# Up projections of a mixture of experts as three fp32r products instead of one fp32 product, with the weights split on chip one chunk at a time

## The chip, the cores and the metric

The kernel runs on one core of one Trainium2 chip. A core has five engines that run their own instruction streams and meet at semaphores: TensorE (PE; its weight loads are listed apart as PEld), VectorE (DVE), ScalarE (ACT), GpSimd (POOL) and SyncE (SP). DMA transfers are started from the queues of SP, ACT and POOL and move data on 16 DMA engines. The metric is the device time of one execution in microseconds (us); smaller is better.

## The reference, cut to what matters

The whole model is a token mixer, a recurrence, a mixture of experts, an attention layer and a quantised feed-forward layer. The change is in the mixture of experts, which computes for every one of 32·257 tokens (`D` = 256, `I` = 512, 8 experts of which 2 are chosen, and one shared expert):

```python
def swiglu(x):
    g = x[..., ::2]
    l = x[..., 1::2]
    g = jnp.minimum(g, LIMIT)
    l = jnp.clip(l, -LIMIT, LIMIT)
    return g * jax.nn.sigmoid(ALPHA * g) * (l + 1.0)
...
h = swiglu((xt @ ew1 + eb1) * (xt @ ew3 + eb3))
return (acc + ce[:, None] * (h @ ew2 + eb2), None)
...
shared = swiglu((xt @ sw1 + sb1) * (xt @ sw3 + sb3)) @ sw2 + sb2
return (routed + shared).reshape(b, s, d)
```

The two products with `ew1` and `ew3` are the up projections (256 to 1024 columns each), the one with `ew2` is the down projection (512 to 256).

## The kernel before, in words

Ahead of the experts, a routing stage has computed for each token its two experts and its two places in a sorted list. `experts` (L1048) then works on tiles of 256 tokens. There are 57 tiles: 17 of the shared expert, which take their tokens from `xn` in SBUF, and 40 of routed tokens, which are read from `xs` in DRAM. The order is written out in `all_tiles` (L1080): 4 shared tiles (lead), 8 times routed-routed-shared (mixed), 24 routed (plain), 5 shared (trail). Every engine runs through the same list with its own function `tile(before, t, after)`; the loops `Fori` hold the repeated parts.

A tile is computed in 4 chunks `h` of 128 hidden pairs. For each chunk:

- PE (`up`, L1215) multiplies 8 pieces of weights (128x128 fp32) with the transposed tokens `xT` (128x256) into one of two PSUM buffers `ps_up`. One `nc.tensor.matmul` of fp32 shows in the trace as two MATMUL records and two LDWEIGHTS records.
- ACT (`chunk`, L1259) adds the bias to the `w3` half and writes `x3`, and later takes the tanh of the gate.
- DVE (`chunk`, L1305) multiplies both halves (`gl`, L1311), clips them (`glc`, L1314 and L1315; the second one sets `half_gate`, which frees the PSUM buffer and `x3`), waits for the tanh, and forms `hT` (L1318, L1320).

`half_gate` is waited for by PE two chunks later and by ACT one chunk later. PE also does the down projection of the tile before (`down`, L1228, 8 products) and the four transposes of the tile after (`turn`, L1202). PE's order within a tile is up(0), down(before), up(1), turn(after), up(2), up(3). `copy_y` on DVE (L1322) takes the result of `down` out of PSUM; for routed tiles ACT then stores it to `ys` (`store`, L1271).

SP (`load`, L1153) fetches for each routed tile its tokens (`xrow`), all its weights and biases (`wt`, 2568 KB, two buffers) and `b2`. It starts once POOL has scattered all tokens to `xs` with 66 indirect DMAs (L1184). After the last routed tile is stored, POOL gathers the routed results back with 66 indirect DMAs (L1195), and DVE adds them to `H` in the trail (`add_routed`, L1336).

## Time and profile before

| | before |
|---|---|
| device time, median of 3 runs | 2596.22 us (2593.29 to 2609.27) |
| device time of the profiled execution | 2605.14 us |
| its span, first to last instruction | 2603.3 us |
| PE busy | 2227.9 us, 86% of the span |
| PEld (weight loads) busy | 1771.8 us, 68% |
| DVE busy | 1658.6 us, 64% |
| ACT busy | 879.7 us, 34% |
| POOL busy | 895.6 us, 34% |
| mean granted TensorE clock | 0.923 of 2.4 GHz |

Shares of busy time are means over stages with different limits; what matters here is the stretch from about 713 us to 1816 us, where the experts run. Records of matmuls overlap, since they are pipelined: their mean duration is longer than their distance, so the cost of one is read from the length of a run of them. A timeline row gives the start, the time covered, the engine, the line, what is written and read, the count, and in brackets how long the engine sat idle before and what ended that.

### The profile page before, as it was taken

What the parts mean: (1) busy time and instruction counts of PE and PEld (TensorE: products, weight loads), DVE (VectorE), ACT (ScalarE), POOL (GpSimd) and SP (SyncE); (2) the same over time, 40 slices, a digit from 0 to 9 for tenths busy, and PEclk for the clock granted to TensorE, in tenths of its full rate; (3) what the DMA queues carried; (4) which work ended last, traced back from release to release, by engine and by line L of the source; (5) the groups of instructions that cost most, each with busy time, mean ns of one, the idle gap of its engine ahead of it and who ended that gap; (6) DMA issues with size and microseconds to landing.
All of it is one profiled execution on the core that took longest, in us unless ns stands there. A gap on an engine that the chain in (4) does not pass through costs nothing. (4 is left out here: it accounts for less than half of the span.)

```text
span 2603.3 us, 37322 instructions
## 1 busy us (share of the span) xinstructions
PE 2227.9 (86%) x11830; PEld 1771.8 (68%) x11846; DVE 1658.6 (64%) x3950; ACT 879.7 (34%) x1679; POOL 895.6 (34%) x1213
## 2 busy tenths in 40 slices
PE   6967898885696999999999999996879999994776
PEld 4645676774585888888888888875766666652443
DVE  4875999995643555555555545566865566536997
ACT  1112333332231333333232323321113555434776
POOL 2555999983172000000000000055454433312554
PEclk9988999997598999999999999998986999986999
DMA  2113000001024332233345454422000000001000
GB/s 57 57 44 162 0 0 0 0 0 43 2 104 158 118 142 107 105 112 140 127 177 186 167 192 162 148 73 78 0 1 2 3 2 2 2 2 57 20 20 21
DMA packets 58727, 181.83 MB, mean 70 GB/s; under 512 B 9039, under 2 KB 45968, under 8 KB 52129
## 3 DMA queue, kind: packets, MB, share of 16 engines
q1 hardware_dynamic: 41504, 153.61, 16.3%
q0 software_dynamic: 6272, 16.85, 2.1%
q10 hardware_dynamic: 10880, 10.49, 1.1%
q8 instruction: 38, 0.62, 0.1%
q14 instruction: 33, 0.26, 0.0%
HBM read 147.02 MB, written 33.64 MB: 69 GB/s over the span
## 5 line engine op out<-in xcount | busy, mean ns | idle before, releaser
L1223 PE MATMUL ex_ps_up<-ex_xT,ex_wt 128*128 128x256 f32 x2560 | 572.9, 380 | 10.0 <-DMA ex_b<-experts_b_dram 10.0
L1223 PEld LDWEIGHTS ex_ps_up<-ex_xT,ex_wt 128*128 128x128 f32 x2560 | 481.5, 190 | 81.6 <-issue 17.0
L1195 POOL DMA_INDIRECT ex_routed<-ys_dram,place x66 | 65.9, 999 | 935.3 <-DMA ys_dram<-ex_yrow 915.5
L1311 DVE SCALAR_TENSOR_TENSOR ex_gl<-ex_ps_up,ex_wt,ex_x 128x256 f32<-128x256 f32 x320 | 140.0, 479 | 261.0 <-ACT ex_x L1264 261.0
L1223 PE MATMUL ex_ps_up<-ex_xT,shared_w 128*128 128x256 f32 x1088 | 246.8, 384 | 3.9 <-DVE ex_glc L1315 3.2
L1223 PEld LDWEIGHTS ex_ps_up<-ex_xT,shared_w 128*128 128x128 f32 x1088 | 208.3, 193 | 33.7 <-issue 4.3
L1264 ACT ACTIVATE ex_x<-ex_ps_up,ex_wt 128x256 f32<-128x256 f32 x320 | 134.4, 471 | 272.5 <-PE ex_ps_up L1223 272.5
L1269 ACT ACTIVATE ex_th<-ex_glc 128x256 f32<-128x256 f32 x228 | 95.0, 417 | 360.5 <-DVE ex_glc L1315 360.5
L1992 DVE CUSTOM_DVE_ANT_0 at_ps_s<-at_ps_s,at_later_key 128x258 f32<-128x258 f32 (+1 forms) x512 | 168.5, 387 | 47.1 <-PE at_ps_s L1834 45.8
L579 PE MATMUL rec_ps_sk<-rec_T,rec_ident 128*128 128x256 f32 (+1 forms) x512 | 139.1, 433 | 66.8 <-DVE rec_T L716 66.8
L517 POOL TENSOR_TENSOR rec_nrm<-rec_ss,rec_half 128x65 f32<-128x65 f32 x16 | 172.7, 10792 | 17.2 <-DVE rec_ss L700 17.2
L579 PEld LDWEIGHTS rec_ps_sk<-rec_T,rec_ident 128*128 128x128 f32 x512 | 107.8, 216 | 98.1 <-DVE rec_T L716 78.8
L1318 DVE SCALAR_TENSOR_TENSOR ex_gate<-ex_th,ex_glc 128x256 f32<-128x256 f32 x228 | 97.0, 425 | 110.1 <-ACT ex_th L1269 110.1
L1233 PE MATMUL ex_ps_y<-ex_wt,ex_hT 128*128 128x256 f32 x640 | 146.6, 382 | 5.1 <-DVE ex_hT L1320 5.1
L1311 DVE SCALAR_TENSOR_TENSOR ex_gl<-ex_ps_up,shared_w,ex_x 128x256 f32<-128x256 f32 x136 | 59.4, 478 | 127.6 <-ACT ex_x L1264 127.6
L1233 PEld LDWEIGHTS ex_ps_y<-ex_wt,ex_hT 128*128 128x128 f32 x640 | 119.4, 190 | 28.7 <-DVE ex_hT L1320 12.5
L1955 ACT ACTIVATE at_pT<-at_ps_st 128x768 f32<-128x768 f32 x128 | 103.8, 811 | 100.0 <-PE at_ps_st L1868 100.0
L1737 POOL CAST at_pad<-qkv 128x128 fp32r (+1 forms) x256 | 64.3, 295 | 196.4 <-PE at_ps_n L1820 196.4
L579 PE MATMUL rec_ps_sq<-rec_Tq,rec_ident 128*128 128x256 f32 (+1 forms) x512 | 117.1, 383 | 2.7 <-ACT rec_th L642 2.7
L1937 ACT ACTIVATE at_qkT<-at_ps_n 128x512 fp32r<-128x512 f32 x128 | 76.3, 596 | 98.9 <-PE at_ps_n L1820 98.8
L579 PEld LDWEIGHTS rec_ps_sq<-rec_Tq,rec_ident 128*128 128x128 f32 x512 | 96.2, 190 | 17.1 <-DVE rec_Tq L737 3.1
L1320 DVE SCALAR_TENSOR_TENSOR ex_hT<-ex_glc,ex_gate 128x256 f32<-128x256 f32 x228 | 96.8, 425 | 7.8
(290 smaller groups left out, 4376.9 us busy)
## 6 DMA issues: line engine op xcount, KB each, us to landing
ex_wt<-experts_dram SPq DMA_DIRECT2D x40, 2568.0 KB, 9.3
xs_dram<-rec_zero_rows SPq DMA_DIRECT2D x10, 1024.0 KB, 12.2
ex_xrow<-xs_dram SPq DMA_DIRECT2D x40, 256.0 KB, 3.0
ys_dram<-ex_yrow ACTq DMA_DIRECT2D x40, 256.0 KB, 3.0
ex_b<-experts_b_dram SPq DMA_DIRECT2D x41, 128.0 KB, 3.1
tok_xa<-tok_x_dram SPq DMA_DIRECT2D x16, 260.0 KB
tok_xr<-tok_xr_dram SPq DMA_DIRECT2D x16, 256.0 KB, 2.8
out_dram<-ff_res SPq DMA_DIRECT2D x32, 128.0 KB, 1.7
```

Source lines behind the costliest of these rows:

```text
L517: norm_steps.then_wait(nc.gpsimd.tensor_tensor(nrm[:, :], ss[:, :], half[:, :], ALU.pow), (consts, 6))
L579: last = nc.tensor.matmul(out[:, 0:(hi - lo) * BW], ident[:, :], product[:, j, lo:hi, :], start=j == 0, stop=j == BW - 1)
L1223: last = nc.tensor.matmul(ps_up[h % 2][:, w, k, :], w13[t.w][:, c, w, k, h * P:(h + 1) * P], xT[t.b][:, c, :], start=c == 0, stop=c == 1)
L1233: last = nc.tensor.matmul(ps_y[:, s, :], hT[t.b][:, h, s * P:(s + 1) * P], w2[t.w][:, h, :], start=h == 0, stop=h == CH - 1)
L1264: last = nc.scalar.activation(x3[:, k, :], ps_up[h % 2][:, 1, k, :], ACT.Identity, bias=b13[t.w][:, h, 1, k:k + 1])
L1269: nc.scalar.activation(th[:, :], glc[:, 0, :], ACT.Tanh, scale=1.702).then_inc(th_done, 1)
L1311: last = nc.vector.scalar_tensor_tensor(gl[:, k, :], ps_up[h % 2][:, 0, k, :], b13[t.w][:, h, 0, k:k + 1], x3[:, k, :], ALU.add, ALU.mult)
L1318: tail_steps.then_wait(nc.vector.scalar_tensor_tensor(gate[:, :], th[:, :], 1.0, glc[:, 0, :], ALU.add, ALU.mult))
L1320: nc.vector.scalar_tensor_tensor(hT[t.b][:, h, :], glc[:, 1, :], 1.0, gate[:, :], ALU.add, ALU.mult).then_inc(h_done, 1)
L1937: nc.scalar.activation(qkT[jb][:, r, :].rearrange("p (a t) -> p a t", a=2)[:, :, 0:2 * P], ps_n[:, :, :, :].rearrange("p a s t -> p a (s t ...
L1955: nc.scalar.activation(pT[r % 4][:, :, :], ps_st[:, :, 0:3 * P], ACT.Exp, scale=QK).then_inc(exp_done, 1)
L1992: last = nc.vector.tensor_tensor_reduce(ps_s[:, hh, lo:hi], ps_s[:, hh, lo:hi], later_key[:, KCOL - (hi - lo):KCOL], 1.0, -3e38, ALU.add, ...
```

## The change: what it does

Each fp32 up product becomes three products of the type fp32r: with weights and tokens each split in a high part (the value copied to fp32r) and a low part (value minus high part), it sums high·high, high·low and low·high. The split of the weights is made on chip. The first 4096 columns of `shared_w` become a staging buffer of four quarters, one for each chunk; the host orders the weights by chunk. SP loads each quarter of a routed expert by itself, when the split of the same quarter of the routed tile before is done. ACT copies the quarter to `high`, DVE subtracts to get `low`; there is one such pair of buffers for the routed experts and one for the shared one, whose split is made once at the start. Beside chunk 0 of a routed tile its own last quarter is split, beside chunks 1, 2 and 3 the quarters 0, 1 and 2 of the tile after it. The tokens are split as well (`split_x`). PE's order becomes up(0), up(1), down(before), turn(after), up(2), up(3). `copy_y` moves on DVE to just ahead of chunk 2, followed by `split_x`. `yrow` has one buffer instead of two, `routed` lies in `xn`, and POOL waits ahead of the gathers also for `x_taken`.

```diff
+    def splits_beside(t, h, after):
+
+        of, part = (t, 3) if h == 0 else (after, h - 1)
+        return [(of, part)] if of and not of.shared else []
+
     CH = I // P
     W13 = 2 * 2 * 2 * I
+
+    def quarter(h):
+        return slice(h * W13 // CH, (h + 1) * W13 // CH)
+
...
-        wt = [m.sb(f"wt{u}", [P, EXPERT_COLS]) for u in range(2)] + [shared_w]
-        w13 = [w[:, 0:W13].rearrange("p (c w g i) -> p c w g i", c=2, w=2, g=2) for w in wt]
-        w2 = [w[:, W13:W13 + CH * D].rearrange("p (h d) -> p h d", h=CH) for w in wt]
-        b13 = [w[:, W13 + CH * D:EXPERT_COLS].rearrange("p (h w g) -> p h w g", h=CH, w=2) for w in wt]
+        staged = shared_w[:, 0:W13]
+        parts = [[m.sb(f"{part}{kind}", [P, W13], F32R) for kind in ("routed", "shared")] for part in ("high", "low")]
+        w13 = [[w[:, :].rearrange("p (h c w g i) -> p h c w g i", h=CH, c=2, w=2, g=2) for w in part]
+               for part in parts]
+        wt = [m.sb(f"wt{u}", [P, EXPERT_COLS - W13]) for u in range(2)] + [shared_w[:, W13:EXPERT_COLS]]
+        w2 = [w[:, 0:CH * D].rearrange("p (h d) -> p h d", h=CH) for w in wt]
+        b13 = [w[:, CH * D:EXPERT_COLS - W13].rearrange("p (h w g) -> p h w g", h=CH, w=2) for w in wt]
...
-        xT = [m.sb(f"xT{b}", [P, 2, MT]) for b in range(2)]
+        xT = [[m.sb(f"xT{part}{b}", [P, 2, MT], F32R) for b in range(2)] for part in ("high", "low")]
...
-        gate = m.sb("gate", [P, MT])
         hT = [m.sb(f"hT{b}", [P, CH, MT]) for b in range(2)]
-        yrow = [m.sb(f"yrow{b}", [P, 2, D]) for b in range(2)]
-        routed = m.sb("routed", [P, RING, 2, D])
+        yrow = m.sb("yrow", [P, 2, D])
+        routed = xn[:, 0:2 * RING, :].rearrange("p (r k) d -> p r k d", k=2)
...
+                expert = args["experts"][bass.ds(e, 1)].rearrange("o p n -> (o p) n")
+                for h in range(CH):
+                    sp.wait_ge(low_done, CH * t.row + h + 1)
+                    sp.dma_start(staged[:, quarter(h)], expert[:, quarter(h)]).then_inc(staged_in[h], 16)
                 if not first:
                     sp.wait_ge(down_done, t.n - t.gap + 1)
-                sp.dma_start(wt[t.w][:, :], args["experts"][bass.ds(e, 1)].rearrange("o p n -> (o p) n"))\
-                    .then_inc(w_in[t.w], 16)
+                sp.dma_start(wt[t.w][:, :], expert[:, W13:EXPERT_COLS]).then_inc(w2_in[t.w], 16)
...
-            for b in range(2):
-                pool.wait_ge(y_out[b], 16 * (GROUPS + 1))
+            pool.wait_ge(x_taken, LEAD + MIXED)
+            pool.wait_ge(y_out, 16 * (ROUTED + 1))
...
                 if h == 0:
-                    if not t.shared:
-                        pe.wait_ge(w_in[t.w], 32 * t.g + 32)
-                    pe.wait_ge(xT_copied, t.n + 1)
+                    pe.wait_ge(x_low, t.n + 1)
+                if not t.shared or first:
+                    pe.wait_ge(low_done, CH * t.split + h + 1)
                 if not first:
                     pe.wait_ge(half_gate, 4 * t.n + h - 1)
                 for w in range(2):
                     for k in range(2):
                         for c in range(2):
-                            last = nc.tensor.matmul(ps_up[h % 2][:, w, k, :],
-                                                    w13[t.w][:, c, w, k, h * P:(h + 1) * P], xT[t.b][:, c, :],
-                                                    start=c == 0, stop=c == 1)
+                            for part, x_part in ((0, 0), (0, 1), (1, 0)):
+                                last = nc.tensor.matmul(ps_up[h % 2][:, w, k, :], w13[part][t.kind][:, h, c, w, k, :],
+                                                        xT[x_part][t.b][:, c, :], start=c == 0 and part == x_part,
+                                                        stop=c == 1 and part == 1)
...
             def tile(before, t, after):
                 up(t, 0, before is None)
+                up(t, 1, before is None)
                 if before:
                     down(before)
-                up(t, 1, before is None)
                 if after:
                     turn(after)
...
+            def split(t, h):
+                if not t.shared:
+                    act.wait_ge(staged_in[h], 16 * t.row + 16)
+                nc.scalar.activation(parts[0][t.kind][:, quarter(h)], staged[:, quarter(h)], ACT.Copy)\
+                    .then_inc(high_done, 1)
+
+            def chunk(t, h, first, splits):
                 q = 4 * t.n + h
+                if h == 0 and not t.shared:
+                    act.wait_ge(w2_in[t.w], 32 * t.g + 32)
                 act.wait_ge(up_done, q + 1)
...
+                for of, part in splits:
+                    split(of, part)
...
+            act.sem_inc(y_out, 16)
             take(lead(0))
             copy(lead(0))
+            for h in range(CH):
+                split(lead(0), h)
...
+            def split(t, h):
+                dve.wait_ge(high_done, CH * t.split + h + 1)
+                nc.vector.tensor_tensor(parts[1][t.kind][:, quarter(h)], staged[:, quarter(h)],
+                                        parts[0][t.kind][:, quarter(h)].bitcast(F32), ALU.subtract)\
+                    .then_inc(low_done, 1)
+
+            def split_x(t):
+                dve.wait_ge(x_high, t.n + 1)
+                nc.vector.tensor_tensor(xT[1][t.b][:, :, :], ps_xT[:, :, :], xT[0][t.b][:, :, :].bitcast(F32),
+                                        ALU.subtract).then_inc(x_low, 1)
+
+            def chunk(t, h, splits):
...
+                for of, part in splits:
+                    split(of, part)
                 dve.wait_ge(th_done, q + 1)
-                tail_steps.then_wait(nc.vector.scalar_tensor_tensor(gate[:, :], th[:, :], 1.0, glc[:, 0, :],
+                tail_steps.then_wait(nc.vector.scalar_tensor_tensor(th[:, :], th[:, :], 1.0, glc[:, 0, :],
                                                                     ALU.add, ALU.mult))
...
-                    dve.wait_ge(y_out[t.b], 16 * t.g + 16)
-                    nc.vector.tensor_tensor(yrow[t.b][:, :, :], ps_y[:, :, :], over(b2[t.w][:, :], 1, 2), ALU.add)\
+                    dve.wait_ge(y_out, 16 * t.row + 16)
+                    nc.vector.tensor_tensor(yrow[:, :, :], ps_y[:, :, :], over(b2[t.w][:, :], 1, 2), ALU.add)\
...
-                    chunk(t, h)
-                    if h == 1 and before:
-                        copy_y(before)
+                    if h == 2:
+                        if before:
+                            copy_y(before)
+                        if after:
+                            split_x(after)
+                    chunk(t, h, splits_beside(t, h, after))
...
+            split_x(lead(0))
+            for h in range(CH):
+                split(lead(0), h)
...
+    w13 = w13.reshape(E + 1, P, 2, 2, 2, I // P, P).transpose(0, 1, 5, 2, 3, 4, 6)
```

On PE, in the loop of plain tiles, from the first up product of a tile to the transposes of the next, as it was before (`ex_ps_up` is an up product, `ex_ps_y` the down projection, `ex_ps_xT` the transposes; ISA and REGISTER_ALU rows are waits and their arithmetic):

```order
L1223 MATMUL ex_ps_up<-ex_xT,ex_wt 128x256 x8
L1229 ISA
L1230 REGISTER_ALU
L1233 MATMUL ex_ps_y<-ex_wt,ex_hT 128x256 x8
L1223 MATMUL ex_ps_up<-ex_xT,ex_wt 128x256 x8
L1206 ISA
L1209 MATMUL ex_ps_xT<-ex_ident,ex_xrow 128x128 x4
```

And the same place now, from the last three products of up(1) to the first three of up(2):

```order
L1244 MATMUL ex_ps_up<-ex_xThigh,ex_highrouted 128x256
L1244 MATMUL ex_ps_up<-ex_xTlow,ex_highrouted 128x256
L1244 MATMUL ex_ps_up<-ex_xThigh,ex_lowrouted 128x256
L1250 ISA
L1251 REGISTER_ALU
L1254 MATMUL ex_ps_y<-ex_wt,ex_hT 128x256 x8
L1226 ISA
L1229 MATMUL ex_ps_xT<-ex_ident,ex_xrow 128x128 x4
L1237 REGISTER_ALU
L1239 REGISTER_ALU
L1244 MATMUL ex_ps_up<-ex_xThigh,ex_highrouted 128x256
```

The down projection has moved behind the second chunk, next to the transposes, and a chunk of up products has 24 rows where it had 8.

On DVE, chunk 1 of a plain tile and what follows it, before:

```order
L1311 SCALAR_TENSOR_TENSOR ex_gl<-ex_ps_up,ex_wt,ex_x 128x256 x2
L1314 TENSOR_SCALAR ex_glc<-ex_gl 128x256
L1315 TENSOR_SCALAR ex_glc<-ex_gl 128x256
L1318 SCALAR_TENSOR_TENSOR ex_gate<-ex_th,ex_glc 128x256
L1320 SCALAR_TENSOR_TENSOR ex_hT<-ex_glc,ex_gate 128x256
L1324 ISA
L1326 ISA
L1327 TENSOR_TENSOR ex_yrow<-ex_ps_y,ex_b 128x512
```

And now:

```order
L1354 SCALAR_TENSOR_TENSOR ex_gl<-ex_ps_up,ex_wt,ex_x 128x256 x2
L1357 TENSOR_SCALAR ex_glc<-ex_gl 128x256
L1358 TENSOR_SCALAR ex_glc<-ex_gl 128x256
L1338 ISA
L1339 TENSOR_TENSOR ex_lowrouted<-shared_w,ex_highrouted 128x1024
L1363 SCALAR_TENSOR_TENSOR ex_th<-ex_th,ex_glc 128x256
L1365 SCALAR_TENSOR_TENSOR ex_hT<-ex_glc,ex_th 128x256
L1369 ISA
L1371 ISA
L1372 TENSOR_TENSOR ex_yrow<-ex_ps_y,ex_b 128x512
L1344 REGISTER_ALU
L1345 TENSOR_TENSOR ex_xTlow<-ex_ps_xT,ex_xThigh 128x512
```

Each chunk of a plain tile has gained a subtraction of 128x1024 between `half_gate` and the tail, and the tile one of 128x512 behind `copy_y`. ACT has gained a copy of 128x1024 in each such chunk, between `x3` and the tanh.

On SP, the loads of one plain tile were one DMA each of `xrow`, `wt` (128x5136) and `b2`; now there are four of 128x1024 between `xrow` and a `wt` of 128x1040, each behind its own wait for `low_done`.

## Rows read from the trace of the kernel before

**Rows 1.** Windows: busy us (count) of PE, PEld, DVE, ACT, POOL; clock; DMA; GB/s.

```profile
800.00:820.00 20.00, 16.34 (x64) 13.80 (x65) 5.92 (x17) 4.37 (x10) 0.00 (x0) 0.78 0.79 303
1400.00:1600.00 200.00, 195.54 (x917) 168.61 (x916) 102.89 (x272) 59.39 (x140) 0.00 (x0) 1.00 0.49 178
```

**Rows 2.** Groups by line, 830 to 1690 us: busy us, mean ns | idle before.

```profile
L1223 PE MATMUL ex_ps_up<-ex_xT,ex_wt 128*128 128x256 f32 x2488 | 557.1, 380 | 10.0 <-DMA ex_b<-experts_b_dram 10.0
...
L1318 DVE SCALAR_TENSOR_TENSOR ex_gate<-ex_th,ex_glc 128x256 f32<-128x256 f32 x188 | 80.0, 425 | 90.8 <-ACT ex_th L1269 90.8
...
L1334 DVE TENSOR_TENSOR H<-H,ex_b 128x512 f32 (+1 forms) x8 | 5.5, 691 | 0.3
```

**Rows 3.** Timeline of a plain tile, from its transposes on.

```profile
1317.77 0.60 PE L1209 MATMUL ex_ps_xT<-ex_ident,ex_xrow 128*128 128x128 f32 x4
1317.97 0.84 ACT L1264 ACTIVATE ex_x<-ex_ps_up,ex_wt 128x256 f32<-128x256 f32 x2 [4.18 <-PE ex_ps_up L1223]
...
1318.20 7.07 PE L1223 MATMUL ex_ps_up<-ex_xT,ex_wt 128*128 128x256 f32 x32
1318.84 0.88 DVE L1311 SCALAR_TENSOR_TENSOR ex_gl<-ex_ps_up,ex_wt,ex_x 128x256 f32<-128x256 f32 x2 [4.14 <-ACT ex_x L1264]
...
1319.96 0.29 DVE L1315 TENSOR_SCALAR ex_glc<-ex_gl 128x256 f32<-128x256 f32 x1
...
1320.73 0.42 DVE L1318 SCALAR_TENSOR_TENSOR ex_gate<-ex_th,ex_glc 128x256 f32<-128x256 f32 x1 [0.48 <-ACT ex_th L1269]
1321.19 0.42 DVE L1320 SCALAR_TENSOR_TENSOR ex_hT<-ex_glc,ex_gate 128x256 f32<-128x256 f32 x1
...
1329.40 3.62 PE L1233 MATMUL ex_ps_y<-ex_wt,ex_hT 128*128 128x256 f32 x16
```

**Rows 4.** Timeline: the transposes in the second routed tile and in the first trail tile.

```profile
824.38 0.60 PE L1209 MATMUL ex_ps_xT<-ex_ident,ex_xrow 128*128 128x128 f32 x4
...
1704.65 0.60 PE L1209 MATMUL ex_ps_xT<-ex_ident,ex_xrow 128*128 128x128 f32 x4
```

**Rows 5.** Queries of single lines: count, ns min/median/max (fp32r: L1851, L1862).

```profile
L1851 PE MATMUL at_ps_m<-at_qkT,at_class_k x128: 274/279/415, 1977.9 to 2321.9; 128*16 128x256 f32 x128
...
L1862 PEld LDWEIGHTS at_ps_st<-at_qkT x256: 182/187/332, 1979.7 to 2342.3; 64*128 64x128 f32 x128
...
L1209 PE MATMUL ex_ps_xT<-ex_ident,ex_xrow x228: 272/273/472, 714.2 to 1769.4; 128*128 128x128 f32 x114
```

**Rows 6.** Timeline of attention: eight fp32r products of L1851, and a chain of loads.

```profile
2049.43 1.10 PE L1851 MATMUL at_ps_m<-at_qkT,at_class_k 128*16 128x256 f32 x8
...
2052.52 0.19 PEld L1832 LDWEIGHTS at_ps_s<-at_qkT 48*128 48x128 f32 x2 [0.17 <-issue]
...
2052.86 0.19 PEld L1865 LDWEIGHTS at_ps_st<-at_qkT 64*128 64x128 f32 x2
```

**Rows 7.** Groups by line, ACT, whole span: busy us, mean ns | idle before.

```profile
L1955 ACT ACTIVATE at_pT<-at_ps_st 128x768 f32<-128x768 f32 x128 | 103.8, 811 | 100.0 <-PE at_ps_st L1868 100.0
...
L1937 ACT ACTIVATE at_qkT<-at_ps_n 128x512 fp32r<-128x512 f32 x128 | 76.3, 596 | 98.9 <-PE at_ps_n L1820 98.8
```

**Rows 8.** Timeline: the last scatter DMA, and the transposes of the first routed tile.

```profile
797.69 0.84 POOL L1184 DMA_INDIRECT xs_dram<-xn,place  x1 [0.30 <-issue]
...
803.38 1.11 PE L1209 MATMUL ex_ps_xT<-ex_ident,ex_xrow 128*128 128x128 f32 x4 [23.19 <-DMA ex_xrow<-xs_dram]
```

**Rows 9.** Timeline: last routed store, last gather, last addition.

```profile
1711.07 0.38 ACTq L1273 DMA_DIRECT2D ys_dram<-ex_yrow  x1
...
1798.85 0.93 POOL L1195 DMA_INDIRECT ex_routed<-ys_dram,place  x1 [0.30 <-issue]
...
1814.78 0.47 DVE L1344 SCALAR_TENSOR_TENSOR H<-ex_routed,share,H 16x256 f32<-16x256 f32 x1
```

**Rows 10.** DMA issues of the experts: count, KB each, median us to landing.

```profile
ex_wt<-experts_dram SPq DMA_DIRECT2D x40, 2568.0 KB, 9.3
...
ex_xrow<-xs_dram SPq DMA_DIRECT2D x40, 256.0 KB, 3.0
```

More of the change, by code:

```diff
@@ L1044, in __init__ @@
         self.w = 2 if self.shared else u
+        self.kind = int(self.shared)
         self.row = None if self.shared else 2 * g + u
+        self.split = 0 if self.shared else self.row + 1
 def experts(nc, H, xn, xs, ys, place, share, whose, shared_w, args):
@@ L1127, in experts @@
         shared_b2_in = m.sem("shared_b2_in")
-        w_in = [m.sem(f"w_in{u}") for u in range(2)]
+        staged_in = [m.sem(f"staged_in{h}") for h in range(CH)]
+        w2_in = [m.sem(f"w2_in{u}") for u in range(2)]
+        high_done = m.sem("high_done")
+        low_done = m.sem("low_done")
         x_in = [m.sem(f"x_in{b}") for b in range(2)]
@@ L1131, in experts @@
         xT_done = m.sem("xT_done")
-        xT_copied = m.sem("xT_copied")
+        x_high = m.sem("x_high")
+        x_low = m.sem("x_low")
         up_done = m.sem("up_done")
@@ L1139, in experts @@
         y_copied = m.sem("y_copied")
-        y_out = [m.sem(f"y_out{b}") for b in range(2)]
+        y_out = m.sem("y_out")
         gathered = [m.sem(f"gathered{s}") for s in range(RING)]
@@ L1255, in copy @@
                 act.wait_ge(xT_done, t.n + 1)
-                nc.scalar.activation(xT[t.b][:, :, :], ps_xT[:, :, :], ACT.Copy).then_inc(xT_copied, 1)
-            def chunk(t, h, first):
+                nc.scalar.activation(xT[0][t.b][:, :, :], ps_xT[:, :, :], ACT.Copy).then_inc(x_high, 1)
+            def split(t, h):
[4 more added lines that the diff above has]
+            def chunk(t, h, first, splits):
                 q = 4 * t.n + h
+                if h == 0 and not t.shared:
+                    act.wait_ge(w2_in[t.w], 32 * t.g + 32)
                 act.wait_ge(up_done, q + 1)
@@ L1281, in tile @@
                 for h in range(CH):
-                    chunk(t, h, before is None and h == 0)
+                    chunk(t, h, before is None and h == 0, splits_beside(t, h, after))
                     if h == 0 and after and after.shared:
@@ L1303, in _ @@
             dve.wait_ge(shared_b2_in, 16)
-            def chunk(t, h):
+            def split(t, h):
[8 more added lines that the diff above has]
+            def chunk(t, h, splits):
                 q = 4 * t.n + h
```

10 lines of the change are left out of this document (4 added, 6 removed).

## The prediction

> **What bounds the kernel now.** I read the windows first, to see which engine is full where the change acts. In the middle of the experts PE is busy for 195.54 of 200 us at the full clock (1.00), DVE for 102.89, ACT for 59.39, and the DMA engines for 0.49 of the time [rows 1]. So there PE sets the pace. The groups by line say with what: 2488 records of up products of routed tiles alone cover 557.1 us, and the idle time ahead of them is 10.0 us in all [rows 2]. The timeline of one tile gives the prices. A run of 32 records covers 7.07 us; one record lasts 0.38, so their distance is (7.07 - 0.38) / 31 = 0.216 us [rows 2, 3]. A chunk is 16 records, 3.45 us, and so is a down projection; four transposes take the 0.43 us from 1317.77 to 1318.20 [rows 3]. Four chunks, one down and one turn are 17.7 us. The measured period is (1704.65 - 824.38) / 48 = 18.34 us from the transposes in the second routed tile to those in the first trail tile, 48 tiles later [rows 4]; the other 0.6 us are hand-overs and loop ends.
>
> At the two ends of the stage something else rules. The first routed tile has its transposes at 803.38, after PE has idled 23.19 us for tokens that POOL was still scattering [rows 8]. After the last routed store at 1711.07 the gathers run on POOL until 1799.78, and the last addition ends at 1815.25 [rows 9].
>
> **The up products.** Removed are 16 fp32 records per chunk, 3.45 us. Added are 24 fp32r products. The trace of before has fp32r products in the attention stage, and each is one record: eight of 256 columns, with small weights of 16 columns, cover 1.10 us, so their distance is (1.10 - 0.279) / 7 = 0.117 us [rows 5, 6]. That is little more than half the distance of fp32 records, at the same number of columns. With 128 columns of weights a load is reported with 0.187 us [rows 5]. In the chain of attention four pairs of such loads follow each other (two more lie between the rows shown) from 2052.52 to 2052.86, a distance of 0.113 us [rows 6]: a load starts before the one ahead of it is through. These loads are of 48 or 64 rows, ours have 128. I take 0.115 us, between the two rows, so 24 × 0.115 = 2.76 us per chunk. Lower end: the 0.109 us between transposes, whose loads are of the full array ((0.60 - 0.273) / 3, [rows 3, 5]). Upper end: 0.187 us, if loads of 128 rows follow one another only when the one before is complete.
>
> The Trainium skill, in "TensorE: Matmul & The Clock Gate", under Part 3, "The mechanism", says that a weight load overlaps matmuls in flight only when it targets other rows of the array. By it each of our products would pay its load and its matmul one after the other, an estimate of 0.187 + 0.108 = 0.295 us (0.108 being half an fp32 record) and a tile of 32 us. The trace does not agree: by the windows PEld is at work for 168.61 and PE for 195.54 of the same 200 us [rows 1], so loads do run under matmuls of the same rows of the array.
>
> **DVE.** Added per chunk with a split: one subtraction of 1024 columns. A subtraction has two tensor operands like the addition of 512 columns at 0.691 us; operations on 256 columns take 0.425 [rows 2]. That is 1.04 ns per column, so 0.691 + 512 × 0.00104 = 1.22 us (not below 0.69, the price of half of it, and not above 1.38, twice that). A chunk's DVE work was 1.41 us from the start of `gl` (1318.84) to `half_gate` (1320.25) and 0.88 us for the two tail operations (1320.73 to 1321.61) [rows 3]. Now it is 1.41 + 1.22 + 0.88 = 3.51 us, four times 14.0, with `copy_y` (unchanged, some 0.69) and `split_x` (0.69, the 512-column row) 15.4 us per tile. PE's own sum is 4 × 2.76 + 3.45 + 0.43 = 14.9 us. So both are nearly full, and the order decides.
>
> **ACT.** The copy of 1024 columns: 0.811 us at 768 columns and 0.596 at 512 (this one to fp32r) [rows 7] give 0.811 + 0.215 = 1.03 us. It follows `x3` while DVE does `gl` and `glc`, which take 1.41 us, so it is done 0.4 us before DVE wants it: nothing. Were that cover gone, each chunk would pay up to 1.03 us.
>
> **One turn of the new cycle.** Start at `half_gate` of chunk 3 of the tile before, which PE's up(1) waits for. PE: up(1) 2.76, down 3.45, turn 0.43, up(2) 2.76 plus 0.16 until its last record has ended: 9.56. ACT's `x3` and DVE to `half_gate` of chunk 2: 1317.97 to 1320.25, 2.28 [rows 3]: 11.84. DVE: split 1.22, tail 0.88, then `gl` and `glc` of chunk 3, whose `x3` is ready by then, 1.41: 15.35. Five hand-overs of some 0.07 us (the gaps of 0.03 to 0.1 us between engines in these rows) make it 15.7 us. The copy and split of the tokens, `copy_y` and chunks 0 and 1 lie beside this chain. Against 18.34 us the tile gains 2.64 us, 48 tiles 126.7 us. Moving down behind up(1) costs nothing by itself: its `hT` is then 2.76 us older, and what is later by it is `copy_y`, ahead of chunk 2, where DVE waits for up(2) anyway.
>
> **Transfers.** A routed tile moves 2568 KB of weights, 256 in, 256 out and 128 of `b2`: 3208 KB in 15.7 us, 210 GB/s. 303 GB/s were reached from 800 to 820 us, and 178 are moved now without being asked for more [rows 1]. Each quarter has its own wait on SP, but it may be fetched right after its last split, or a chunk later where SP still waits for the loads ahead, and is wanted some three chunks on, 11 us; its landing lies between 3.0 us (256 KB) and 9.3 us (2568 KB) [rows 10], by its size of 512 KB near the lower end. Five more issues per tile on SP's queue lie ahead of nothing urgent. I take nothing; the wait of PE for `b2` (10.0 us in all, [rows 2]) moves to ACT and I count no gain for it.
>
> **The ends.** The first up product waits some 2.3 us longer, for ACT's copy (1.03) and DVE's subtraction (1.22) of the first quarter, and the lead tiles are then faster; neither counts, since PE waits for the scatter in any case [rows 8]. In the restart the first quarter lands behind `xrow` while up(2) and up(3) of the lead tile run: nothing, ±3 us. In the trail the gathers are POOL's and stay: from the store to the end of the last one 88.7 us of 104.2 [rows 9]. With landing and the last additions at most 12 us can go; I take 5.
>
> **Sum.** 126.7 + 5 = 132 us off the profiled execution's 2605.14 us; that one lies 8.9 us above the median of the runs shown, 2596.22, so the forecast for a median is 2464 us.
>
> **Rivals.** *Loads in line (slower).* If a load of 128 rows must be complete before the next starts, products are 0.187 us apart, PE needs 96 × 0.187 + 3.9 = 21.8 us per tile, 3.5 more than now: 48 × 3.5 + 10 for the ends, 2775 us. The change turns to a loss from (18.34 - 3.9) / 96 = 0.150 us per product. For it: the reported 0.187. Against it: the chain at 0.113 and the transposes at 0.109. Chance 0.10. The Trainium skill's rule of Part 3 is the extreme of this case, some 3260 us; as the windows speak against it, it has 0.01 of that 0.10.
> *DVE behind (smaller gain).* If hand-overs or the split make DVE wait in every chunk, 0.2 to 0.5 us each, the tile takes 16.6 to 18 us: 2510 to 2575 us, middle 2545. For it: DVE's 15.4 us are all in order on one queue, and it would have six waits per chunk. Chance 0.10.
> *Weights late (no change).* If DMA moves no more than the 178 GB/s of now, a tile lasts 18.3 us and the time stays near 2590 us. Against it: 303 GB/s in a burst. Chance 0.04.
> *Faster still.* At 0.109 us and with DVE fully hidden a tile takes 14.5 to 14.9 us: 2400 to 2425 us. Chance 0.02.
> That fp32r products would run as several passes is excluded by the 128 records of 128 calls [rows 5].
>
> **Numbers.** The forecast, a tile of 14.9 to 16.6 us, spans 2425 to 2510 us and has 0.74. Up to 2550 us it takes in about half of *DVE behind*, which makes 0.79, near 8 in 10; the likely case alone is 2425 to 2510. About 1% (26 us) is what a measurement of this kernel can tell from no change. Faster by more: 0.74 + 0.10 + 0.02 = 0.86; same 0.04; slower 0.10.
>
> **What will show it.** Up products 0.11 to 0.12 us apart in a chunk (0.19 would be the first rival); transposes of consecutive plain tiles 15.7 us apart; the subtraction at 1.2 us and the copy at 1.0; DVE busy some 90% between 900 and 1550 us and idle mostly for `x3` once per tile; PE idle mainly for `glc`; ACT hardly waiting for the staged quarters. It would be wrong if the loads do not overlap, if the granted clock falls below 1.00 with the new short waits of PE, or if the quarters land late.

## The result and the profile after

| | before | after |
|---|---|---|
| device time, median | 2594.76 us (2591.83 to 2609.27, 4 runs) | 2454.26 us (2447.07 to 2468.86, 4 runs) |
| span of the profiled execution | 2603.3 us | 2451.3 us |
| PE / PEld busy | 2227.9 / 1771.8 us | 2079.2 / 1732.0 us |
| DVE / ACT busy | 1658.6 / 879.7 us | 1858.2 / 1030.6 us |
| mean granted clock | 0.923 | 0.922 |

The ratio is 0.9457, with a 95% interval of 0.9428 to 0.9486. The forecast was 2464 us.

Where the 152.0 us between the two profiled spans come from, by the rows that answer [rows 4, 8, 9] (the 48 tiles end with the transposes made in the first trail tile):

| stretch | before | after | gained |
|---|---|---|---|
| up to the transposes of the second routed tile | 824.38 | 823.82 | 0.6 |
| the 48 tiles behind them | 880.27 | 743.47 | 136.8 |
| from there to the end of the last addition | 110.60 | 102.19 | 8.4 |
| the stages behind the experts, unchanged | 788.05 | 781.82 | 6.2 |

The last 6.2 us are not put down to the change: the code there is the same. Between the medians the gain is 140.5 us.

Windows of after (columns as in [rows 1]):

```profile
800.00:820.00 20.00, 13.84 (x97) 13.50 (x98) 11.00 (x22) 7.82 (x14) 0.15 (x1) 0.77 0.67 222
1000.00:1200.00 200.00, 199.88 (x1502) 192.25 (x1501) 168.61 (x378) 106.95 (x208) 0.00 (x0) 1.00 0.47 146
1200.00:1400.00 200.00, 199.84 (x1494) 191.51 (x1493) 181.44 (x388) 118.27 (x218) 0.00 (x0) 1.00 0.69 210
```

PE shows 99.9% busy at the full clock, DVE 84% among the mixed tiles and 91% among the plain ones; 210 GB/s are moved without PE or ACT waiting for a transfer. That reads like a kernel that is bound by PE alone. The timelines say otherwise. Transposes on PE, for the first routed tile, then for consecutive tiles (the third of these rows is for a shared tile), and 48 tiles after the second row:

```profile
805.05 1.11 PE L1229 MATMUL ex_ps_xT<-ex_ident,ex_xrow 128*128 128x128 f32 x4 [31.67 <-DMA ex_xrow<-xs_dram]
823.82 0.60 PE L1229 MATMUL ex_ps_xT<-ex_ident,ex_xrow 128*128 128x128 f32 x4
839.36 0.60 PE L1229 MATMUL ex_ps_xT<-ex_ident,ex_xrow 128*128 128x128 f32 x4
854.64 0.60 PE L1229 MATMUL ex_ps_xT<-ex_ident,ex_xrow 128*128 128x128 f32 x4
...
1567.29 0.60 PE L1229 MATMUL ex_ps_xT<-ex_ident,ex_xrow 128*128 128x128 f32 x4
```

There are two periods: 15.54 us where the next tile is routed, and 15.28 us behind the transposes of a shared tile, where no split lies beside chunk 2. The mean over the 48 tiles is 15.49. One turn of a plain tile, by engine (a product of L1244 is one row; of PE only those around the two waits stand here):

```profile
1312.20 0.29 DVE L1358 TENSOR_SCALAR ex_glc<-ex_gl 128x256 f32<-128x256 f32 x1
1312.35 0.28 PE L1244 MATMUL ex_ps_up<-ex_xThigh,ex_lowrouted 128*128 128x256 f32 x1
1312.64 0.36 PE L1244 MATMUL ex_ps_up<-ex_xThigh,ex_highrouted 128*128 128x256 f32 x1
...
1315.57 3.62 PE L1254 MATMUL ex_ps_y<-ex_wt,ex_hT 128*128 128x256 f32 x16
...
1319.02 0.60 PE L1229 MATMUL ex_ps_xT<-ex_ident,ex_xrow 128*128 128x128 f32 x4
1319.38 0.36 PE L1244 MATMUL ex_ps_up<-ex_xThigh,ex_highrouted 128*128 128x256 f32 x1
...
1322.50 0.84 ACT L1293 ACTIVATE ex_x<-ex_ps_up,ex_wt 128x256 f32<-128x256 f32 x2 [2.25 <-PE ex_ps_up L1244]
1323.37 0.88 DVE L1354 SCALAR_TENSOR_TENSOR ex_gl<-ex_ps_up,ex_wt,ex_x 128x256 f32<-128x256 f32 x2 [1.08 <-ACT ex_x L1293]
1324.49 0.28 DVE L1358 TENSOR_SCALAR ex_glc<-ex_gl 128x256 f32<-128x256 f32 x1
1324.70 1.22 DVE L1339 TENSOR_TENSOR ex_lowrouted<-shared_w,ex_highrouted 128x1024 fp32r<-128x1024 f32 x1
1326.62 0.87 DVE L1354 SCALAR_TENSOR_TENSOR ex_gl<-ex_ps_up,ex_wt,ex_x 128x256 f32<-128x256 f32 x2
1327.74 0.29 DVE L1358 TENSOR_SCALAR ex_glc<-ex_gl 128x256 f32<-128x256 f32 x1
1327.88 0.28 PE L1244 MATMUL ex_ps_up<-ex_xThigh,ex_lowrouted 128*128 128x256 f32 x1
1328.17 0.36 PE L1244 MATMUL ex_ps_up<-ex_xThigh,ex_highrouted 128*128 128x256 f32 x1
```

The last product of up(0) starts at 1312.35, and `half_gate` of chunk 3 is set by the clip that ends at 1312.49. Only then, at 1312.64, does the first product of up(1) start: 0.29 us after the product ahead of it instead of 0.118. PE waits here, and no idle time shows, because the record of the product ahead is 0.28 us long. From 1312.49 the turn can be followed to the next one: 0.15 to the first product, 2.93 to down, 3.45 to the transposes, 0.36, then 3.12 to ACT's `x3`, 2.27 to the end of the clip of chunk 2 (1324.77), 3.26 to that of chunk 3 (1328.03). The sum is 15.54 us, the period. PE's own stream is not far below it: the tiles in which PE does not wait here take 15.28 us.

### The profile page after: what moved, and what is told of

The parts are those of the page before. It is cut to its first block and busy times, and to the rows that moved or that the text cites. A ratio compares the mean times of both kernels' runs of the same rounds, so it can differ in the third digit from the quotient of the medians.

```text
span 2451.3 us, 42371 instructions
## 1 busy us (share of the span) xinstructions
PE 2079.2 (85%) x13670; PEld 1732.0 (71%) x13670; DVE 1858.2 (76%) x4171; ACT 1030.6 (42%) x1843; POOL 896.3 (37%) x1213
## 5 line engine op out<-in xcount | busy, mean ns | idle before, releaser
L1244 PE MATMUL ex_ps_up<-ex_xThigh,ex_highrouted 128*128 128x256 f32 x1280 | 366.5, 286 | 1.6 <-DVE ex_glc L1358 1.1
L1244 PE MATMUL ex_ps_up<-ex_xThigh,ex_lowrouted 128*128 128x256 f32 x1280 | 360.3, 281 | 0.0
L1244 PE MATMUL ex_ps_up<-ex_xTlow,ex_highrouted 128*128 128x256 f32 x1280 | 360.1, 281 | 0.0
L1244 PEld LDWEIGHTS ex_ps_up<-ex_xThigh,ex_highrouted 128*128 128x128 f32 x1280 | 240.9, 188 | 8.9 <-issue 8.9
L1244 PEld LDWEIGHTS ex_ps_up<-ex_xTlow,ex_highrouted 128*128 128x128 f32 x1280 | 241.1, 188 | 0.0
L1244 PEld LDWEIGHTS ex_ps_up<-ex_xThigh,ex_lowrouted 128*128 128x128 f32 x1280 | 240.9, 188 | 0.0
L1339 DVE TENSOR_TENSOR ex_lowrouted<-shared_w,ex_highrouted 128x1024 fp32r<-128x1024 f32 x160 | 194.8, 1218 | 36.6 <-ACT ex_highrouted L1282 36.6
L1282 ACT ACTIVATE ex_highrouted<-shared_w 128x1024 fp32r<-128x1024 f32 x160 | 169.1, 1057 | 36.9 <-DMA shared_w<-experts_dram 36.9
L517 POOL TENSOR_TENSOR rec_nrm<-rec_ss,rec_half 128x65 f32<-128x65 f32 x16 | 172.6, 10789 | 17.2 <-DVE rec_ss L700 17.2
L1244 PE MATMUL ex_ps_up<-ex_xThigh,ex_highshared 128*128 128x256 f32 x544 | 159.7, 293 | 15.3 <-DVE ex_glc L1358 12.2
L1244 PE MATMUL ex_ps_up<-ex_xTlow,ex_highshared 128*128 128x256 f32 x544 | 156.7, 288 | 0.0
L1244 PE MATMUL ex_ps_up<-ex_xThigh,ex_lowshared 128*128 128x256 f32 x544 | 156.7, 288 | 0.0
```

What stands on the lines that cost most here:

```text
L517: norm_steps.then_wait(nc.gpsimd.tensor_tensor(nrm[:, :], ss[:, :], half[:, :], ALU.pow), (consts, 6))
L1244: last = nc.tensor.matmul(ps_up[h % 2][:, w, k, :], w13[part][t.kind][:, h, c, w, k, :], xT[x_part][t.b][:, c, :], start=c == 0 and part = ...
L1282: nc.scalar.activation(parts[0][t.kind][:, quarter(h)], staged[:, quarter(h)], ACT.Copy)\
L1339: nc.vector.tensor_tensor(parts[1][t.kind][:, quarter(h)], staged[:, quarter(h)], parts[0][t.kind][:, quarter(h)].bitcast(F32), ALU.subtract)\
```

## The experiments

Each is an edit of one of the two kernels; `...` in a diff marks lines left out. Ratios are to the kernel before, with their 95% intervals; the changed kernel has 0.9457.

| run | edit | median us | ratio |
|---|---|---|---|
| e1 | after, down ahead of up(1) | 2653.74 | 1.0235 (1.0191 to 1.0278) |
| e2 | before, down behind up(1) | 2661.74 | 1.0278 (1.0230 to 1.0326) |
| e3 | after, one more subtraction beside chunk 2 | 2499.88 | 0.9621 (0.9604 to 0.9638) |
| e4 | after, low parts of weights on POOL | 2645.44 | 1.0183 (1.0149 to 1.0218) |
| e5 | after, quarter 1 split ahead of chunk 2 | 2450.17 | 0.9429 (0.9401 to 0.9457) |
| e6 | after, six leading tiles | 2425.60 | 0.9338 (0.9321 to 0.9355) |
| e7 | e5 and e6 | 2422.96 | 0.9331 (0.9319 to 0.9343) |
| e8 | after, fewer waits on PE | 2440.24 (one run) | |
| e9 | e2, weights loaded in two pieces | 2557.86 | 0.9846 (0.9827 to 0.9865) |
| e10 | after, half the columns in most products | 2434.07 (one run) | |
| e11 | e7 and e8 | 2420.29 | 0.9305 (0.9284 to 0.9326) |
| e12 | e4 with `gl` in PSUM | 2497.83 | 0.9620 (0.9597 to 0.9642) |

**Which bound: PE's stream or the turn through DVE?** e3 adds work to DVE at the one place where the turn passes it.

```diff
-            def split(t, h):
+            def split(t, h, twice=False):
...
+                if twice:
+                    nc.vector.tensor_tensor(spare[:, :], staged[:, quarter(h)],
+                                            parts[0][t.kind][:, quarter(h)].bitcast(F32), ALU.subtract)
...
-                    split(of, part)
+                    split(of, part, twice=h == 2)
```

> The changed kernel with a second subtraction of 128x1024 (result thrown away) on DVE beside chunk 2 of the tile ahead of a routed one, at the place where the predicted turn goes through DVE. Theory A (PE sets the pace; DVE waits 1.26 us per tile for x3 and has that much room): it costs 0 to 15 us: 2454 to 2469 us. Theory B (the turn through DVE sets the pace): 1.14 us in each of 40 tiles, 46 us: 2500 us.

It cost 45.6 us, 1.14 in each of 40 tiles, and the 15.54 us became 16.67, while the 15.28 us stayed. Theory B, the recorded turn, holds; theory A falls. DVE's wait for `x3` is as long as before, and PE now shows the wait that had been covered (timeline of one tile; waits of PE from 1250 to 1550 us: total, times, longest):

```profile
1318.19 0.88 DVE L1358 SCALAR_TENSOR_TENSOR ex_gl<-ex_ps_up,ex_wt,ex_x 128x256 f32<-128x256 f32 x2 [1.17 <-ACT ex_x L1294]
```

```profile
PE ex_ps_up L1245 <- DVE ex_glc L1362: 20.7, 18, 1.2
```

So an engine that idles 1.2 us per tile had no room at all behind `half_gate` of chunk 2. e5 moves one of the four splits into that idle gap, on ACT (the copy) and on DVE (the subtraction).

```diff
-        return [(of, part)] if of and not of.shared else []
+        return [(of, part)] if of and not of.shared and h != 2 else []
...
                         copy(after)
+                        if not after.shared:
+                            split(after, 1)
...
                             split_x(after)
+                            if not after.shared:
+                                split(after, 1)
```

> The changed kernel with one of the four splits of a tile moved: quarter 1 is split ahead of chunk 2, in the gap in which DVE waits for x3, instead of behind half_gate of chunk 2. Nothing is added or left out. Theory B (the turn half_gate of chunk 3, up(1), down, turn, up(2), x3, chunk 2, split, tail, chunk 3 sets the pace of routed tiles): the turn loses 1.1 us and falls under PE's own sum; tiles ahead of a routed tile take 15.3 us like those ahead of a shared one, instead of 15.54, and 39 times 0.25 us make some 10 us: 2444 us (2438 to 2450). Theory A (PE's stream with its extra waits on low_done sets the pace): the tile stays at 15.54 us and the time at 2454 us.

The tiles fell to 15.28 and 15.38 us in turn (some mixed ones 15.5 to 15.8); the 48 tiles took 737.33 us instead of 743.47. That is theory B again. The forecast of 10 us was too high: 6.1 came of it, and the first routed tile took 21.17 us instead of 18.77. DVE has no gap there, as it starts late on the first quarter: the second subtraction delays chunk 2, PE waits 1.98 us for `glc` instead of 0.94, and behind that wait its products come 0.21 us apart for some 3 us. The medians, 4 us apart, do not tell the two kernels from each other. In the trace the split fills the gap (DVE, timeline):

```profile
1306.55 1.21 DVE L1341 TENSOR_TENSOR ex_lowrouted<-shared_w,ex_highrouted 128x1024 fp32r<-128x1024 f32 x1
1307.88 0.88 DVE L1356 SCALAR_TENSOR_TENSOR ex_gl<-ex_ps_up,ex_wt,ex_x 128x256 f32<-128x256 f32 x2
```

e8 asked for the share of the waits themselves:

```diff
-                if h == 0:
-                    pe.wait_ge(x_low, t.n + 1)
-                if not t.shared or first:
+                if first:
+                    if h == 0:
+                        pe.wait_ge(x_low, t.n + 1)
                     pe.wait_ge(low_done, CH * t.split + h + 1)
```

> The changed kernel, in which PE no longer waits for low_done and x_low of later tiles (half_gate, which it waits for as well, is set behind them on the same queue of DVE). Theory A (the waits themselves, one more per chunk of a routed tile, make the 0.25 us between 15.54 and 15.28): tiles of 15.28 us throughout, some 10 us faster. Theory B (the turn through DVE): tiles ahead of routed ones stay at 15.5 us.

The tiles ahead of a routed one took 15.46 to 15.51 us: 0.05 of the 0.26 us hang on the waits, the rest on the turn. The lower time of that one run is no evidence, as the 48 tiles account for 2 us of it.

**What the move of down is worth.** e1 undoes it in the changed kernel, as shown here; e2 makes it in the kernel before, by the reverse of these lines.

```diff
                 up(t, 0, before is None)
-                up(t, 1, before is None)
                 if before:
                     down(before)
+                up(t, 1, before is None)
```

> The changed kernel with one line moved back: PE does the down projection ahead of the second chunk again, everything else stays. Theory A (PE's own stream of products sets the pace of a tile, and the down projection has to lie where its input is ready): the last hT of a tile is written some 4.9 us after the end of its up(3), up(0) of the next tile covers only 2.8 of it, so PE stands still some 2 us in front of down, the tile goes from 15.5 to about 17.2 us, and 50 tiles cost some 80 us: 2535 us (2500 to 2570). Theory B (as the prediction had it: the move costs and brings nothing by itself, a turn through half_gate, up(1), up(2) and DVE sets the pace): with down out of that turn the tile gets no longer, 2454 us or up to 20 us less.

> The kernel before with that one line of the change alone: fp32 up products, and the down projection behind the second chunk. Theory A: in fp32 up(0) lasts 3.45 us and hT is ready 3.7 us after up(3), so PE had waited only 5.1 us in all for hT; the move brings 0 to 5 us: 2590 us (2580 to 2600). Theory B: the same, 2595 us. A difference of more than 15 us either way would speak against both.

Both were far off. In e1 the wait for `hT` is there with its 2.0 us, but in most tiles PE also waits 0.7 to 1.5 us for `half_gate` ahead of up(1), which was not expected. Tiles of 17.2 us are there too, every third one in the mixed part; in these the wait for `hT` is 1.0 to 1.3 us. Most others take 19 to 21 us. Timeline of down in a tile of 17.2 and in one of 21.0 us, and windows of the second (as in [rows 1]):

```profile
1263.83 3.72 PE L1254 MATMUL ex_ps_y<-ex_wt,ex_hT 128*128 128x256 f32 x16 [1.25 <-DVE ex_hT L1365]
...
1303.40 5.41 PE L1254 MATMUL ex_ps_y<-ex_wt,ex_hT 128*128 128x256 f32 x16 [2.00 <-DVE ex_hT L1365]
```

```profile
1302.00:1304.00 2.00, 0.60 (x2) 0.51 (x3) 1.97 (x5) 1.54 (x3) 0.00 (x0) 0.86 0.45 119
1304.00:1306.00 2.00, 2.00 (x6) 1.65 (x5) 1.97 (x5) 0.42 (x1) 0.00 (x0) 0.50 0.71 236
1306.00:1308.00 2.00, 2.00 (x9) 1.64 (x9) 0.56 (x2) 0.00 (x0) 0.00 (x0) 0.78 0.43 90
1308.00:1310.00 2.00, 2.00 (x16) 1.92 (x15) 0.00 (x0) 0.00 (x0) 0.00 (x0) 1.00 0.58 189
```

After the wait the granted clock is 0.50 (1.2 of 2.4 GHz) for some 3.4 us, and down takes 5.41 us instead of 3.72. Of the 48 tiles 39 have a wait of 2.0 to 2.15 us for `hT`; in 33 of them down takes 5.4 us, in the other 6 it takes 3.72. A plain tile takes 20.3 us in the first case and 18.6 in the second, so the fallen clock costs 1.7 of the 4.8 us above 15.5, and the two waits most of the rest. In e3 PE waited up to 1.2 us per tile and the clock stayed at 1.00.

In e2 the mixed tiles do go faster, from 18.26 to 17.70 us: what PE had lost in each was the wait of down for `hT`, most of it covered by a record, as in this row of the kernel before (timeline):

```profile
1054.85 3.72 PE L1233 MATMUL ex_ps_y<-ex_wt,ex_hT 128*128 128x256 f32 x16 [0.28 <-DVE ex_hT L1320]
```

But the plain tiles took 20.4 to 24.3 us. The load of the weights waits until down has released the buffer, down is now later, and the 2568 KB land too late (the row names `b2`, which is queued right behind them); the clock falls after that wait as well (timeline and window of e2):

```profile
1327.32 9.79 PE L1223 MATMUL ex_ps_up<-ex_xT,ex_wt 128*128 128x256 f32 x32 [3.68 <-DMA ex_b<-experts_b_dram]
```

```profile
1326.00:1330.00 4.00, 2.68 (x6) 2.19 (x7) 0.85 (x2) 0.41 (x1) 0.00 (x0) 0.50 0.29 102
```

e9 tests this: the same move, but only the columns that down reads, and the biases beside them, still wait for it. PE still waits for all loads of the tile.

```diff
+                expert = args["experts"][bass.ds(e, 1)].rearrange("o p n -> (o p) n")
+                if not first:
+                    sp.wait_ge(up_done, 4 * (t.n - t.gap) + 4)
+                sp.dma_start(wt[t.w][:, 0:W13], expert[:, 0:W13]).then_inc(w_in[t.w], 16)
                 if not first:
                     sp.wait_ge(down_done, t.n - t.gap + 1)
-                sp.dma_start(wt[t.w][:, :], args["experts"][bass.ds(e, 1)].rearrange("o p n -> (o p) n"))\
-                    .then_inc(w_in[t.w], 16)
+                sp.dma_start(wt[t.w][:, W13:EXPERT_COLS], expert[:, W13:EXPERT_COLS]).then_inc(w_in[t.w], 16)
...
-                        pe.wait_ge(w_in[t.w], 32 * t.g + 32)
+                        pe.wait_ge(w_in[t.w], 48 * t.g + 48)
```

> The kernel before (fp32 up products) with the down projection behind the second chunk, and with the weights of a routed expert loaded in two pieces: the 4096 columns of the up projections as soon as the up products of the tile that used the buffer are done, the 1040 columns of the down projection and the biases when its down projection is done. Theory W (the move is worth 0.55 us per tile, but makes the load of 2568 KB start later and land some 3.7 us too late in the plain tiles): with the early load all tiles take 17.7 us: 2597 - 50 x 0.6 = 2567 us (2558 to 2575). The rival (the transfers themselves are too slow, or something else in the plain tiles waits): 2600 us and more, PE waiting for a DMA as before.

All 48 tiles take 17.70 to 17.71 us (849.88 in all), PE is full at 1.00, and the time is 41 us below that of the kernel before (2599.19 us beside this run). The transposes at both ends of the 48 tiles, and a window:

```profile
827.09 0.60 PE L1212 MATMUL ex_ps_xT<-ex_ident,ex_xrow 128*128 128x128 f32 x4
...
1676.97 0.60 PE L1212 MATMUL ex_ps_xT<-ex_ident,ex_xrow 128*128 128x128 f32 x4
```

```profile
1400.00:1600.00 200.00, 200.00 (x950) 176.11 (x949) 107.51 (x284) 64.08 (x149) 0.00 (x0) 1.00 0.54 187
```

So with fp32 products the order, together with the early load, is worth 30.4 of the 136.8 us in the 48 tiles; the other 106.4 come with the rest of the change, the fp32r products. The shares hold in this sequence only: with fp32r products the order is worth 199 us (e1), and without it those products lose. The trail, 100.4 us in e9 and 110.6 before, gains by the order too.

**What limits a product.** e10 halves the columns that pass in five of six products, not the loads; the second half of the tokens is left out of these products:

```diff
+                                cols = slice(0, MT if c == 0 and part == x_part else MT // 2)
-                                last = nc.tensor.matmul(ps_up[h % 2][:, w, k, :], w13[part][t.kind][:, h, c, w, k, :],
-                                                        xT[x_part][t.b][:, c, :], start=c == 0 and part == x_part,
+                                last = nc.tensor.matmul(ps_up[h % 2][:, w, k, cols], w13[part][t.kind][:, h, c, w, k, :],
+                                                        xT[x_part][t.b][:, c, cols], start=c == 0 and part == x_part,
```

> The changed kernel in which five of six up products move 128 tokens instead of 256; the second half of the tokens is left out of them. Weight loads stay as they are. If the passing of the columns sets the 0.118 us between products, the five come 0.06 us apart; if the load of 128 columns of weights sets it, they stay at some 0.11 us. Only the distance inside a chunk counts here; the tile as a whole is then set by DVE at some 13 to 15 us.

Products of 128 columns, one by one on PE, and a load of PEld among them:

```profile
1303.33 0.22 PE L1245 MATMUL ex_ps_up<-ex_xTlow,ex_highrouted 128*128 128x128 f32 x1
1303.39 0.27 PE L1245 MATMUL ex_ps_up<-ex_xThigh,ex_lowrouted 128*128 128x128 f32 x1
1303.50 0.27 PE L1245 MATMUL ex_ps_up<-ex_xThigh,ex_highrouted 128*128 128x128 f32 x1
1303.61 0.28 PE L1245 MATMUL ex_ps_up<-ex_xTlow,ex_highrouted 128*128 128x128 f32 x1
```

```profile
1303.55 0.19 PEld L1245 LDWEIGHTS ex_ps_up<-ex_xTlow,ex_highrouted 128*128 128x128 f32 x1
```

They stay 0.11 us apart. The first two rows stand behind a product of 256 columns that has held them up, and are only 0.06 apart: 128 columns do not need the 0.11, the stream of loads sets it. For 256 columns this leaves two limits side by side. Loads alone allow 0.113 us; products of 256 columns with a load of only 16 columns are 0.117 us apart [rows 5, 6]. Which of the two sets the 0.118 of the change is not shown. (The Trainium skill, "TensorE: Matmul & The Clock Gate", section "LDWEIGHTS (loading the stationary operand)", gives the number of columns divided by 1.2 in ns for a load, an estimate of 107 ns for ours. The distance of 0.113 us agrees roughly, the reported 0.19 us does not.)

**A place for DVE's work.** e4 gives the subtractions to POOL, which is idle there.

```diff
+            def split(t, h):
+                pool.wait_ge(high_done, CH * t.split + h + 1)
+                nc.gpsimd.tensor_tensor(parts[1][t.kind][:, quarter(h)], staged[:, quarter(h)],
+                                        parts[0][t.kind][:, quarter(h)].bitcast(F32), ALU.subtract)\
+                    .then_inc(low_done, 1)
...
                     .then_inc(half_gate, 1)
-                for of, part in splits:
-                    split(of, part)
                 dve.wait_ge(th_done, q + 1)
```

> The changed kernel with the subtractions of the routed weights (four of 128x1024 per tile, 1.22 us each) taken off DVE and given to POOL, which is idle there and needs about 2.35 us for one by its row for 128x1024. Theory A (PE sets the pace): no gain, 2454 us (2446 to 2462), tile still 15.5 us, DVE's busy share falls from 0.91 to about 0.6. Theory B (the turn through DVE sets the pace): the turn gets 1.1 us shorter, until PE's sum of 15.2 us stops it: 15 to 40 us faster. Theory C: POOL at work slows DVE's operations down; then DVE's mean durations rise above 0.42 and 0.48 us and the time may rise.

It lost 191 us to the changed kernel. In the timeline a clip of 0.29 us that starts behind POOL's subtraction ends only when that has ended:

```profile
1350.62 2.52 POOL L1210 TENSOR_TENSOR ex_lowrouted<-shared_w,ex_highrouted 128x1024 fp32r<-128x1024 f32 x1 [2.35 <-ACT ex_highrouted L1295]
1350.82 2.48 DVE L1371 TENSOR_SCALAR ex_glc<-ex_gl 128x256 f32<-128x256 f32 x1
...
1355.78 0.86 DVE L1367 SCALAR_TENSOR_TENSOR ex_gl<-ex_ps_up,ex_wt,ex_x 128x256 f32<-128x256 f32 x2
1355.99 2.35 POOL L1210 TENSOR_TENSOR ex_lowrouted<-shared_w,ex_highrouted 128x1024 fp32r<-128x1024 f32 x1 [2.85 <-ACT ex_highrouted L1295]
```

`gl`, which reads one operand from PSUM, keeps its 0.86 us beside POOL. e12 is to tell whether the source of the clips matters:

```diff
-        gl = m.sb("gl", [P, 2, MT])
+        gl = m.ps("gl", [P, 2, MT])
```

> The kernel whose low parts are made by POOL, with one more edit: gl lies in PSUM instead of SBUF, so that the two clips (tensor_scalar, 0.29 us each alone, up to 2.49 us while POOL is at work) read PSUM. Theory D (the clips are held up because DVE and POOL share a way into SBUF that a tensor_scalar on SBUF data needs): from PSUM they take 0.3 to 0.5 us beside POOL, the turn is 0.7 us or more shorter than that of the changed kernel, tiles take 15.3 us, 2445 us (2435 to 2460). Theory E (POOL at work holds up DVE in any case, or these clips for their output in SBUF): they stay near 2.4 us and the time near 2645 us.

Theory D was right on the clips, and its time wrong by 53 us. The clips take 0.42 us beside POOL, but now the tail operation that reads `th` and `glc`, both in SBUF, is held up, with a mean of 1.02 us from 1200 to 1550 us instead of 0.42 (2.41 at most, in the first routed tile):

```profile
1358.41 0.42 DVE L1370 TENSOR_SCALAR ex_glc<-ex_gl 128x256 f32<-128x256 f32 x1
1358.48 2.39 POOL L1210 TENSOR_TENSOR ex_lowrouted<-shared_w,ex_highrouted 128x1024 fp32r<-128x1024 f32 x1 [4.01 <-ACT ex_highrouted L1295]
1358.76 0.41 DVE L1371 TENSOR_SCALAR ex_glc<-ex_gl 128x256 f32<-128x256 f32 x1
...
1359.65 1.50 DVE L1374 SCALAR_TENSOR_TENSOR ex_th<-ex_th,ex_glc 128x256 f32<-128x256 f32 x1 [0.48 <-ACT ex_th L1313]
```

(The Trainium skill, "SBUF — State Buffer", section "Who interferes with whom", says that POOL and a DVE instruction which takes a second port, or which has two inputs in SBUF while POOL reads SBUF, shut each other out for a whole instruction, and that the first to start goes on. Both traces agree with it: the clip of 2.48 us in e4 and the tail operation of 1.50 in e12 end just behind POOL's subtraction.)

**A faster kernel.** The tiles of the change are shorter, so PE idles 31.67 us instead of 23.19 in front of the first routed tile. e6 leads with six shared tiles:

```diff
-    MIXED = 8
+    MIXED = 6
-    LEAD = 4
+    LEAD = 6
```

> The changed kernel with two constants changed: six shared tiles lead and six are mixed in, instead of four and eight. The faster tiles of the change leave PE idle for 31.67 us in front of the first routed tile, until POOL has scattered all tokens. Two more shared tiles of 15.3 us fit in there. If nothing else takes the place of the wait, it is 30 us faster than the changed kernel: 2425 us (2418 to 2440). The rival: plain tiles, which ask for 210 GB/s, are then 28 instead of 24, or the first weights land late; then the gain is under 15 us.

It gained 28.7 us. The row that was 805.05 above now shows

```profile
805.46 0.66 PE L1229 MATMUL ex_ps_xT<-ex_ident,ex_xrow 128*128 128x128 f32 x4 [1.15 <-DMA ex_xrow<-xs_dram]
```

> Both of the last two edits together: six leading tiles, and quarter 1 split ahead of chunk 2. The two act in different places (the start of the routed tiles, and the turn of each of them), so they should add up: 2454 - 30 - 10 = 2414 us (2405 to 2430).

> Six leading tiles, quarter 1 split ahead of chunk 2, and no waits of PE for low_done and x_low after the first tile. The routed tiles should come to 15.28 us: some 3 us less than the kernel with the first two edits: 2420 us (2412 to 2425).

e7 and e11 came to 2422.96 and 2420.29 us. Of the 10 us that e5 was to add, 2.6 are left, and its interval overlaps that of e6. e6 alone is clearly faster than the changed kernel (0.9338 against 0.9457, with intervals that do not touch); e11 has the lowest median of all, but its interval overlaps those of e6 and e7.

## Why the prediction was right, and where it was off

The turn on which the forecast rests is the bound, and the forecast is 9.7 us above the median. Against the profiled execution its sum was 132 us where 152.0 were gained: 10.1 of the missing 20 are the turn's, 3.4 the trail's, 0.6 the restart's, and 6.2 lie in unchanged stages; that the execution shown of before lay 8.9 us above the median that the forecast started from, and that of after 1.2 below its own, gives half of it back. So the closeness is in part luck. Step by step:

- **The turn.** It gave 15.7 us; 15.54 is measured. The terms of PE came out larger (up(1) 2.93 for 2.76, up(2) with the transposes 3.48 for 3.35), the way on DVE from one `half_gate` to the next shorter (3.26 for 3.51, since an operation starts some 0.08 us before the record ahead of it ends), and the hand-overs outside these terms cost 0.15 for 0.35: errors of both signs that cancel in part. PE's own sum, 14.9 in the prediction, is 15.28, so the turn lies only 0.26 us above PE's stream. That nine of the 48 tiles have no split beside chunk 2, and take 15.28, was not seen. Together these are the 10.1 us: 15.7 less 15.49, 48 times.
- **The product** was mis-sized a little: 0.118 us for 0.115. "Loads in line" did not come; a load is reported with 0.188 us and the next starts 0.118 after it. The rule of Part 3 in the Trainium skill's "TensorE: Matmul & The Clock Gate" ("The mechanism") disagrees with the trace again: PEld is busy for 191.51 and PE for 199.84 of the same 200 us. The prediction left open which of load and columns sets the distance; both come to nearly the same here, 0.113 us (e10) and 0.117 [rows 6].
- **DVE and ACT.** The subtraction took 1.218 us for the 1.22 of the sum, the copy 1.057 for 1.03. Groups from 830 to 1540 us (columns as in [rows 2]):

```profile
L1339 DVE TENSOR_TENSOR ex_lowrouted<-shared_w,ex_highrouted 128x1024 fp32r<-128x1024 f32 x152 | 185.1, 1218 | 0.0
L1282 ACT ACTIVATE ex_highrouted<-shared_w 128x1024 fp32r<-128x1024 f32 x151 | 159.6, 1057 | 0.0
```

- **"Moving down behind up(1) costs nothing by itself"** is the step that failed. The 0.6 us per tile that the prediction put down to hand-overs and loop ends went away with the move and the early load: the tiles of e9 take 17.70 us, as the prediction's sum of products does, instead of 18.34. In the mixed tiles it was the wait for `hT` (18.26 to 17.70 us in e2). So the move brings 30 us in the kernel of before (e9), and without it the new products lose to the old kernel (e1). The total survived because the new period was built from the absolute terms of the new turn and not from the old period.
- **Transfers at nothing:** right. But the prediction did not see that the move needs weights of the up projections that do not wait for down: with one load per tile the same order loses 65 us in the kernel of before (e2), with two it gains 41 (e9). The change loads by quarters that wait for the split alone.
- **The ends.** Restart 0.6 us (taken as 0, ±3), trail 8.4 for 5. The scatter still ends the wait; the idle time ahead of it grew, and e6 collects it.
- **What was to show it.** DVE idles mainly for `x3`, once per tile, and is 84% busy among the mixed tiles and 91% among the plain ones, where some 90% was said for both. The granted clock stayed at 1.00. PE's wait for `glc` is real, but did not show as idle time.
- **The other rivals.** "Weights late" did not come. Of "DVE behind" the mechanism is there, but with 0.26 us once per tile, not in every chunk.
